# Clearing a 45 MB table behind the load of the features, in shorter runs and with a halt, and 32 gathers issued one stage earlier

## The chip, the cores and the metric

One core of one Trainium2 chip runs the whole program in one launch. Its engines work side by side and meet only at semaphores: TensorE (PE, with its weight loads PEld), VectorE (DVE), ScalarE (ACT), GpSimd (POOL) and SyncE (SP), and 16 DMA engines that serve the queues of SP, ACT and POOL together. The metric is device time in microseconds. The profile is one execution of its own.

## The reference

Two graph layers over 3125 nodes of 256 features and 50,000 edges, sorted by their target:

```python
h = relu(layernorm(x))
x = x + gat2(h, W1, a1, W2, a2, src, dst)       # two attention layers, 4 heads and 1 head
h = relu(layernorm(x))
x = x + ggnn(h, src, dst, edge_weight, edge_weight_n2, ...)

# one attention layer
z  = h @ W1.T ; es, ed = z . a_src, z . a_dst
al = softmax over the edges of one target of leaky(es[src] + ed[dst])
m  = segment_sum(al * z[src], dst)              # then elu, and the same again with W2

# gated graph layer
a_in  = segment_sum((hn @ W_in + b_in)[src] * iw, dst)
a_out = segment_sum((hn @ W_out + b_out)[dst] * ow, src)
```

The last sum runs against the order of the edges. The kernel computes it with dense blocks: a DRAM table `back` of 25 x 128 rows of 3625 numbers holds the weight of each (target, source) pair, must be zero before weights are written into it, and is read back late in the program.

## The kernel before

Nodes lie in NT = 25 tiles of TN = 125. Edges lie in chunks of 128, one "item" is a chunk cut by a tile of targets, and there are NI = 416 items. The code is written by hand for each engine: a block holds one instruction stream for each engine, streams meet at semaphores, and all engines wait for one another at the end of a block. What the change touches:

**First block** (lines 385 to 468). SP loads the edges, writes the records `rec_dst` (L392) and issues 4 of the 25 clears of `back` (`clear_back`, L349 to 352, one DMA of 128 runs of 14,500 bytes each, all from the SP queue). ACT loads the features `x_sb` (L467) in two DMAs with runs of 1024 bytes. DVE counts the edges of each tile (L281). A second, nearly empty block tests whether the edges must be sorted; they need not.

**Front block** (from L1508). SP issues the other 21 clears. DVE computes row statistics (`row_stats`, L664), then the item list (`find`), the key columns (`keys_v`), the fields of the items (`split`), 46 comparison steps (`early.all_vector`, L1399), `cells_v`, `all_done` and `close`. The last four instructions of `close` (L609) bring local row, index, weight and source tile of the items from PSUM; PE turned them just before (`turn`, L643). PE and ACT run the projection z = h W1 tile by tile (`project`), and after the last tile ACT stores all of z (L799, `whole_store`, 3.2 MB in runs of 1024 bytes). POOL runs `keys`, `fetch` (4 gathers of records, L615), `cells`, `spread_rows` and `firsts_out` (small DMAs that wait for one another), waits for all clears (`s_zero`) and for the cells (`s_cells`), and sends the first 168 columns of weights into `back` (`send_back`, L1485, one indirect DMA for each column). DVE, PE, ACT and SP meet at a fence, f3, then compute the softmax over edges (`edge_softmax`), whose last step is the ACT instructions L1012 and L1013. POOL isn't part of the fences.

**First aggregation** (`aggregate("ag1", ...)`, L1030). For each item POOL gathers 128 rows of z (L1058, one indirect DMA, ring of RB = 32 buffers), ACT scales two heads (L1076, L1078), DVE makes the selection (L1145), scales the other two heads (L1149) and adds the product to the accumulator (L1162), and PE multiplies (L1214). Beside it runs one comparison step for every 8 items (PE L1386 and L1392, DVE L1399). POOL takes its indices from a small copy that ACT makes for 8 items at a time (L1070), up to a turn of 32 items ahead. The loop of ACT makes the copy for the first 8 items of the next turn only behind the scaling of the first 16 items of the present one:

```python
for g in range(IXB):
    for k in range(g * G, (g + 1) * G):
        scale(i * UN + k, k % RB, i * (UN // RB) + k // RB)
    if g >= 1:
        indices(i + 1, g - 1)
indices(i + 1, IXB - 1)
```

A clear DMA is issued without any wait but for room in its queue. The functions that the change touches:

## Time and profile before

| | us |
|---|---|
| median of 3 runs | 2528.56 (2527.43 to 2531.32) |
| the profiled execution, its own time | 2526.37 |
| its span | 2524.1 |
| row statistics start | 84.85 |
| sending of weights (POOL) | 192.02 to 424.12 |
| first gather of the first aggregation | 432.39 |
| last gather of it | 953.82 |

Over the span PE is busy 1831.1 us, DVE 1597.8, POOL 1677.5, ACT 467.3. All times below count from the start of the span. In the views, a row of the timeline gives start, duration, engine, line, operation, what is written and read, how often, and in brackets the idle time before it with what ended it. "SPq" and "ACTq" are the DMA-issuing instructions; their duration is that of the issue, not of the transfer.

### The profile page before, as it was taken

What the parts mean: (1) busy time and instruction counts of PE and PEld (TensorE: products, weight loads), DVE (VectorE), ACT (ScalarE), POOL (GpSimd) and SP (SyncE); (2) the same over time, 40 slices, a digit from 0 to 9 for tenths busy, and PEclk for the clock granted to TensorE, in tenths of its full rate; (3) what the DMA queues carried; (4) which work ended last, traced back from release to release, by engine and by line L of the source; (5) the groups of instructions that cost most, each with busy time, mean ns of one, the idle gap of its engine ahead of it and who ended that gap; (6) DMA issues with size and microseconds to landing.
All of it is one profiled execution on the core that took longest, in us unless ns stands there. A gap on an engine that the chain in (4) does not pass through costs nothing. (4 is left out here: it accounts for less than half of the span.)

```text
span 2524.1 us, 44094 instructions
## 1 busy us (share of the span) xinstructions
PE 1831.1 (73%) x8957; PEld 1212.4 (48%) x8958; DVE 1597.8 (63%) x5135; ACT 467.3 (19%) x1860; POOL 1677.5 (66%) x1759
## 2 busy tenths in 40 slices
PE   0485771776676666461788988885389999999985
PEld 0245761444444444450333333333278778778752
DVE  3498995777777777682655555556455555555556
ACT  0310001555555555000000000001100000000024
POOL 2327776777777776776777777777676666666632
PEclk9995555778777878555666555565799999999999
DMA  9946860333333332790333333332355565555523
GB/s 343 426 136 147 161 126 13 105 106 106 105 105 105 107 105 58 205 238 1 100 104 106 104 105 105 104 105 73 108 184 176 185 198 182 173 195 195 167 87 116
DMA packets 141711, 351.51 MB, mean 139 GB/s; under 512 B 40221, under 2 KB 60885, under 8 KB 135112
## 3 DMA queue, kind: packets, MB, share of 16 engines
q0 software_dynamic: 73536, 166.29, 23.0%
q1 hardware_dynamic: 58336, 175.80, 22.0%
q10 hardware_dynamic: 9738, 8.49, 1.3%
q14 instruction: 88, 0.72, 0.1%
q8 instruction: 13, 0.21, 0.0%
HBM read 283.63 MB, written 66.82 MB: 139 GB/s over the span
## 5 line engine op out<-in xcount | busy, mean ns | idle before, releaser
L1058 POOL DMA_INDIRECT ag_rowb<-z_tab,ag_ixb x832 | 790.1, 950 | 269.1 <-issue 222.1
L1162 DVE TENSOR_TENSOR acc<-acc,bank 125x261 f32 (+2 forms) x1248 | 526.6, 422 | 478.3 <-PE bank L1210 434.5
L1210 PE MATMUL bank<-ag_rowb,ag_selb 128*125 128x257 f32 (+1 forms) x1664 | 694.2, 516 | 120.6 <-DVE ag_selb L1142 50.8
L1210 PEld LDWEIGHTS bank<-ag_rowb,ag_selb 128*125 128x125 f32 x1664 | 346.3, 238 | 450.3 <-DVE ag_selb L1142 269.1
L1058 POOL DMA_INDIRECT ag_rowb<-h_tab,ag_ixb x416 | 400.1, 962 | 194.8 <-issue 110.2
L1485 POOL DMA_INDIRECT back<-stage_bw,stage_bp x392 | 402.6, 1027 | 133.4 <-issue 122.5
L1918 PE MATMUL bank<-hb,block_in 125*125 125x257 f32 (+1 forms) x1450 | 375.1, 381 | 35.6 <-DMA block_in<-back 35.6
L1214 PE MATMUL bank<-ag_scl,ag_selb 128*125 128x261 f32 x832 | 295.6, 511 | 50.4 <-ACT ag_scl L1078 17.1
L1918 PEld LDWEIGHTS bank<-hb,block_in 125*125 125x125 f32 (+1 forms) x1450 | 272.6, 188 | 80.3 <-DMA block_in<-back 36.4
L1214 PEld LDWEIGHTS bank<-ag_scl,ag_selb 128*125 128x125 f32 x832 | 196.2, 252 | 131.5 <-DVE ag_selb L1145 66.2
L909 PE MATMUL bank<-s_part,es_sel_o 125*128 125x100 bf16 (+1 forms) x2496 | 155.8, 234 | 117.1 <-DVE es_e L891 48.5
L1078 ACT ACTIVATE ag_scl<-ag_rowb,w_all 128x64 f32<-128x64 f32 x832 | 237.9, 333 | 0.0
L1070 ACT ACTIVATE ag_ixb<-dst_index 128x8 int32 (+1 forms) x156 | 31.0, 204 | 1028.5 <-PE bank L1210 940.5
L909 PEld LDWEIGHTS bank<-s_part,es_sel_o 125*128 125x128 bf16 x2496 | 139.5, 124 | 126.4 <-issue 70.4
L1386 PE MATMUL bank<-key_part,ident_b 98*128 98x512 bf16 x297 | 93.8, 432 | 141.7 <-DVE match L1399 124.8
L1142 DVE TENSOR_SCALAR ag_selb<-col,dst_local,w_all 128x125 f32<-128x125 f32 x416 | 147.6, 355 | 35.8 <-PE bank L1210 35.4
L1142 DVE TENSOR_SCALAR ag_selb<-col,dst_local,dst_weight 128x125 f32<-128x125 f32 x416 | 148.2, 357 | 33.8 <-PE bank L1210 29.0
L1145 DVE TENSOR_SCALAR ag_selb<-col,dst_local 128x125 f32<-128x125 f32 x416 | 125.6, 302 | 58.3 <-PE bank L1214 45.5
L1149 DVE TENSOR_TENSOR ag_scl<-ag_rowb,w_all 128x128 f32<-128x128 f32 x416 | 119.3, 287 | 28.7 <-DMA ag_rowb<-z_tab,ag_ixb 25.9
L1076 ACT ACTIVATE ag_scl<-w_all 128x5 f32 (+1 forms) x416 | 85.8, 206 | 218.2 <-DMA ag_rowb<-z_tab,ag_ixb 176.2
L1399 DVE SCALAR_TENSOR_TENSOR match<-bank,key_col,upto 128x128 bf16<-128x128 f32 x392 | 123.1, 345 | 3.4 <-PE bank L1386 2.9
L1386 PEld LDWEIGHTS bank<-key_part,ident_b 98*128 (+1 forms) x297 | 22.5, 103 | 183.0 <-issue 158.3
(302 smaller groups left out, 1617.4 us busy)
## 6 DMA issues: line engine op xcount, KB each, us to landing
back<-zero SPq DMA_DIRECT2D x25, 1812.5 KB, 44.4
block_in<-back SPq DMA_DIRECT2D x25, 1812.5 KB, 8.5
es_rows_l<-row_local SPq DMA_DIRECT2D x104, 256.0 KB
es_rows_o<-row_other SPq DMA_DIRECT2D x104, 256.0 KB
ag_rowb<-z_tab,ag_ixb POOLq DMA_INDIRECT x832, 2.8
ag_rowb<-h_tab,ag_ixb POOLq DMA_INDIRECT x416, 2.8
back<-stage_bw,stage_bp POOLq DMA_INDIRECT x392
gate_tab<-base_res SPq DMA_DIRECT2D x25, 250.0 KB
```

The costliest lines, as they stand in the source:

```text
L909: nc.tensor.matmul(o, sel_o[0:TN, b, k * CH:(k + 1) * CH], s_part[:, m, 0:H * NT], start=(m == 0), stop=(m == 2))
L1058: nc.gpsimd.indirect_dma_start(rows[:, k % RB, 0:D], None, table, bass.IndirectOffsetOnAxis(ap=ix[:, k:k + 1], axis=0)).then_inc(s_rows[k ...
L1078: last = nc.scalar.activation(scaled[:, k % RING, h * HID:(h + 1) * HID], rows[:, k, h * HID:(h + 1) * HID], ACT.Copy, scale=w_all[:, bass ...
L1142: nc.vector.tensor_scalar(o, col[:, 0:TN], it["local"][:, bass.ds(n, 1)], weight[:, bass.ds(n, 1)], ALU.is_equal, ALU.mult).then_inc(s_sel, 1)
L1145: nc.vector.tensor_scalar(o, col[:, 0:TN], it["local"][:, bass.ds(n, 1)], None, ALU.is_equal).then_inc(s_sel, 1)
L1149: nc.vector.tensor_tensor(scaled[:, k % RING, HH * HID:D].rearrange("e (h o) -> e h o", o=HID), rows[:, k, HH * HID:D].rearrange("e (h o) ...
L1162: nc.vector.tensor_tensor(o, o, bank[k % BANKS][0:TN, 0:W], ALU.add).then_inc(s_added, 1)
L1210: nc.tensor.matmul(o[:, 0:W], sel[:, k % RING, :], rows[:, k, 0:W], start=True, stop=True).then_inc(s_product, 1)
L1214: nc.tensor.matmul(o[:, 0:W], sel[:, k % RING, :], scaled[:, k % RING, :], start=True, stop=True).then_inc(s_product, 1)
L1399: return nc.vector.scalar_tensor_tensor(match[:, b, k, :], bank[4 + b][:, k * CH:(k + 1) * CH], key_col[:, bass.ds(j, 1)], upto[:], ALU.is ...
L1485: nc.gpsimd.indirect_dma_start(back, bass.IndirectOffsetOnAxis(ap=stage_bp[:, h, k:k + 1], axis=0), stage_bw[:, h, k:k + 1], None).then_in ...
L1918: last = nc.tensor.matmul(bank[4][0:TN, 0:HW], block_in[0:high, b, t * TN:(t + 1) * TN], hb[0:high, t * HW:(t + 1) * HW], start=(t == 0), ...
```

## The change

- The clears become 125 DMAs of 128 runs of 2900 bytes (RUN = 725 numbers) where there were 25 with runs of 14,500 bytes. 25 are issued in the first block, behind a new wait for both DMAs of `x_sb`; 50 at the start of the front block; then SP waits until z is stored, and issues the last 50. SP waits for all 125 before the fence f3, and POOL before it sends weights, as before.
- The turning of the item fields (PE `turn`) and their copies (DVE, the new `land`) are moved ahead of the comparison steps, with the index first and a copy of the first 32 indices into `ahead_ix`; the turning of the cells (`cells_t`) goes behind them.
- POOL moves `firsts_out` forward, waits for the index and for the store of z, and issues the first 32 gathers of the first aggregation into `ahead_rows` before it waits for clears and cells and sends weights.
- The aggregation takes those buffers over and its POOL stream starts at the second turn.

```diff
+RUN = NB * TN // 5
...
-        zero = sb("zero", [128, NB * TN], F32, first_scope)
-        FIRST_ZEROS = 4
+        zero = sb("zero", [128, RUN], F32, first_scope)
+        CLEARS = NT * NB * TN // RUN
+        FIRST_CLEARS, CLEARS_AHEAD = CLEARS // 5, CLEARS * 3 // 5
...
                     sp.wait_ge(s_blank, 1)
-                    clear_back(sp, 0, FIRST_ZEROS)
+                    sp.wait_ge(s_x, 32)
+                    clear_back(sp, 0, FIRST_CLEARS)
                     sp.wait_ge(s_rd, 16)
...
+            def land(dve, s_landed):
+                c = Chain(dve, sem(name + "_c4"))
+                v = nc.vector
                 dve.wait_ge(s_tr, 1)
...
+                for b, to in ((1, it["index"]), (0, it["local"]), (2, it["weight"]), (3, high)):
+                    c(v.tensor_copy(to[:].rearrange("e (p q) -> e q p", q=IQ),
+                                    bank[b][:, 0:NI].rearrange("e (q p) -> e q p", q=IQ)))
+                    if b == 1:
+                        c(v.tensor_copy(ahead_ix[:], it["index"][:, 0:AHEAD]))
+                        dve.sem_inc(s_landed, 1)
+                dve.sem_inc(s_landed, 1)
...
-                        turn(0, True)
+                        if ahead is None:
+                            turn(0, True)
                         with pool.Fori(1, NI // UN) as i:
                             turn(i)
...
-                @block.sync
-                def _(sp):
-                    clear_back(sp, FIRST_ZEROS, NT)
...
+                    @block.sync
+                    def _(sp):
+                        clear_back(sp, FIRST_CLEARS, CLEARS_AHEAD)
+                        sp.wait_ge(flow.s_stored[0], 32)
+                        clear_back(sp, CLEARS_AHEAD, CLEARS)
...
                         find(dve)
                         keys_v(dve)
                         split(dve)
+                        land(dve, s_landed)
                         early.all_vector(dve)
...
-                        cells_t(pe)
+                        keys_taken(pe)
+                        turn(pe)
                         pe.wait_ge(flow.s_taken, NT + 2)
                         early.all_tensor(pe)
-                        cells_taken(pe)
-                        turn(pe)
+                        pe.wait_ge(s_landed, 2)
+                        cells_t(pe)
...
                         spread_rows(pool)
+                        firsts_out(pool)
+                        pool.wait_ge(s_landed, 1)
+                        pool.wait_ge(flow.s_stored[0], 32)
+                        for k in range(AHEAD):
+                            nc.gpsimd.indirect_dma_start(ahead_rows[:, k, 0:D], None, z_tab,
+                                                         bass.IndirectOffsetOnAxis(ap=ahead_ix[:, k:k + 1], axis=0)).then_inc(s_ahead[k], 16)
...
-                    firsts_out(pool)
-                    pool.wait_ge(s_zero, 16 * NT)
+                    pool.wait_ge(s_zero, 16 * CLEARS)
                     pool.wait_ge(s_cells, 1)
                     send_back("bk1", pool, 0, part1)
+                @block.sync
+                def _(sp):
+                    sp.wait_ge(s_zero, 16 * CLEARS)
+
                 fence(block, "f3")
```

AHEAD is 32. The rest of the diff opens and closes buffers at other places, so that the new ones outlive the front block.

## Rows read from the trace of the kernel before

**Rows 1.** Waits of DVE, first 420 us: who, for whom, total, times, longest
```profile
DVE stats L664 <- DMA x_sb<-in_x: 53.2, 1, 53.2
```
**Rows 2.** Timeline of the first block and start of the next, several engines
```profile
11.90 17.29 ACTq L467 DMA_DIRECT2D x_sb<-in_x  x2
14.04 84.55 SPq L351 DMA_DIRECT2D back<-zero  x25
31.54 0.14 DVE L441 CAST disorder<-falls 1x1 int32<-1x1 f32 x1
35.67 0.77 POOL L1280 DMA_DIRECT2D bk_row<-rec_dst  x1 [31.32 <-POOLq L143]
```
**Rows 3.** DMA queues, 14 to 19 us: packets, MB, share of 16 engines
```profile
q10 hardware_dynamic: 1209, 1.24, 111.7%
```
**Rows 4.** DMA queues, 30 to 50 us (q1 is SP's, q10 ACT's)
```profile
q1 hardware_dynamic: 551, 7.05, 82.8%
q10 hardware_dynamic: 548, 0.56, 7.9%
```
**Rows 5.** DMA packets and SP's queue, 85 to 100 us
```profile
DMA packets 496, 6.42 MB, mean 428 GB/s; under 512 B 53, under 2 KB 53, under 8 KB 53
q1 hardware_dynamic: 496, 6.42, 101.1%
```
**Rows 6.** ACT's DMA queue, 142 to 144 us, and then 136 to 158 us
```profile
q10 hardware_dynamic: 709, 0.73, 105.8%
...
q10 hardware_dynamic: 3154, 3.20, 59.7%
```
**Rows 7.** The page's DMA issues: count, KB each, median us from issue to landing
```profile
back<-zero SPq DMA_DIRECT2D x25, 1812.5 KB, 44.4
```
**Rows 8.** Timeline of the front block: ACT, POOL, DVE
```profile
136.35 9.57 ACTq L799 DMA_DIRECT2D z_tab<-acc  x2
...
133.30 0.69 POOL L619 DMA_DIRECT2D tile_tab<-id_tcol_i  x1 [0.98 <-POOL bk_a L1317]
...
161.64 2.17 POOL L1325 DMA_DIRECT2D first_i<-first_tab  x4 [1.42 <-DMA first_tab<-bk_firsts_i]
...
188.75 0.85 DVE L1348 COPY cell<-bank 128x392 f32<-128x392 f32 x1
...
192.02 0.21 POOL L1480 COPY stage_bp<-back_at 128x28 int32<-128x28 int32 x1 [28.21 <-DVEq L1425]
...
196.75 0.21 DVE L814 CAST s_part<-s_tab 125x100 bf16<-125x100 f32 x1 [0.69 <-DVEq L154]
```
**Rows 9.** Timeline, end of the front block and start of the aggregation
```profile
423.16 0.96 POOL L1485 DMA_INDIRECT back<-stage_bw,stage_bp  x1 [0.30 <-issue]
...
423.47 0.94 ACT L1013 ACTIVATE w_all<-dst_weight 128x416 f32<-128x416 f32 x1
...
432.39 1.00 POOL L1058 DMA_INDIRECT ag_rowb<-z_tab,ag_ixb  x1 [8.27 <-ACT ag_ixb L1070]
...
438.59 0.21 ACT L1076 ACTIVATE ag_scl<-w_all 128x5 f32 x1 [6.74 <-DVEq L1134]
...
441.85 5.74 PE L1214 MATMUL bank<-ag_scl,ag_selb 128*125 128x261 f32 x16
```
**Rows 10.** The gathers of the aggregation: durations (min, median, max), first and last start
```profile
L1058 POOL DMA_INDIRECT ag_rowb<-z_tab,ag_ixb x416: 942/946/1209, 432.4 to 953.8; - x139
```
**Rows 11.** Waits of ACT, 460 to 960 us
```profile
ACT ag_scl L1076 <- DMA ag_rowb<-z_tab,ag_ixb: 170.8, 298, 1.1
```
**Rows 12.** Timeline of PE: comparison steps, one for every 8 items, one left out
```profile
480.94 0.82 PE L1386 MATMUL bank<-key_part,ident_b 98*128 98x512 bf16 x3 [1.46 <-DVE match L1399]
492.64 1.27 PE L1386 MATMUL bank<-key_part,ident_b 98*128 98x512 bf16 x3 [2.10 <-DVE match L1399]
501.40 0.82 PE L1386 MATMUL bank<-key_part,ident_b 98*128 98x512 bf16 x3 [2.10 <-DVE match L1399]
...
521.20 1.46 PE L1386 MATMUL bank<-key_part,ident_b 98*128 98x512 bf16 x3 [1.36 <-DVE match L1399]
```

More of the change, by code:

```diff
@@ L644, in turn @@
                 pe.drain().then_inc(s_tr, 1)
-            return find, split, close, fetch, spread_rows, turn
+            return find, split, close, land, fetch, spread_rows, turn
         def row_stats(block, name, done=None, ready=None):
@@ L1029, in aggregate @@
                 ix = sb(name + "_ixb", [128, UN], I32, scope)
-                rows = sb(name + "_rowb", [128, RB, D + 1], F32, scope)
+                rows = sb(name + "_rowb", [128, RB, D + 1], F32, scope) if ahead is None else ahead[0]
+                if ahead is not None:
+                    held.extend(s_rows)
                 sel = sb(name + "_selb", [128, RING, TN], F32, scope)
@@ L1366, in cells_t @@
                 pe.drain().then_inc(s_tr2, 1)
-            def taken(pe):
-                pe.wait_ge(s_ev, 2)
-            return keys, cells, firsts_out, vector, cells_v, tensor, cells_t, taken
+            return keys, cells, firsts_out, vector, cells_v, tensor, cells_t, keys_taken
         class Matches:
@@ L1539, in build @@
                 row_stats(block, "st1", s_norm, s_x)
-                keys, cells, firsts_out, keys_v, cells_v, keys_t, cells_t, cells_taken = back_cells(block, scope)
+                keys, cells, firsts_out, keys_v, cells_v, keys_t, cells_t, keys_taken = back_cells(block, scope)
                 early = Matches("bm1", 0, EARLY)
```

34 lines of the change are left out of this document (20 added, 14 removed).

## The prediction

> **What bounds the kernel now.** I read the waits of DVE over the front first. There the reader is to see one wait of 53.2 us for the features, far longer than any other [rows 1]: the row statistics, and all that follows, begin at 84.85 us, though the load was issued at 11.90 [rows 2]. The DMA queues say why. Alone, the load moves 1209 packets of 1 KB in 5 us, 242 a us [rows 3]. Beside the clears the two queues take turns packet by packet, 548 against 551, and a clear's packet is 14,500 bytes [rows 4], so the features get 27 packets a us. Second, the end of the front block: POOL's last sending DMA starts at 423.16 and ACT's last instruction at 423.47 [rows 9], two chains of one length. POOL's began to send at 192.02, after 28.2 us in which it waited for DVE [rows 8]. Third, the first aggregation. 416 gathers go out from 432.39 to 953.8 [rows 9, 10], one in 521.4/415 = 1.257 us, and ACT waited 298 times, 170.8 us in all, for one to land [rows 11]: it runs at the pace of POOL's issue.
>
> **The change, part by part.** The sum is made against the profiled execution, 2526.37 us, of which the span is 2524.1. The median of the three runs is 2.2 us above it.
>
> *The load of x.* 3125 packets, of which some 1350 are done by 19.0 us (1209 of [rows 3] and the first 140). The other 1775 at 242 a us take 7.3, the records (784 KB at 428 GB/s [rows 5]) 1.9, and I add 2.5 for uneven engines and the way to the semaphore: x lands at **31 us**, from 29 to 38 (the upper end if it has a thin tail as the store of z, which took from 136 to 158 us [rows 6]).
>
> *One clear.* 128 runs on 16 engines are 8 packets each. A 14,500-byte packet costs 16 x 15 x 1.011 / 443 = 0.548 us of its engine (496 less 53 small ones [rows 5]), a 1024-byte one 16 x 2 x 1.058 / 709 = 0.048 [rows 6]. The straight line between them gives 0.117 for 2900 bytes, so a clear takes 8 x 0.117 and a semaphore, **0.95 us** (390 GB/s). Bounds: 0.87 at the old rate of 428 GB/s [rows 5], and 1.50 at the 248 GB/s of the load of x [rows 3], which is the nearest to a price for short runs in a bad case. I take the middle value since it rests on both packet sizes. All 125 take 119 us; the old ones took 106.
>
> *The first block.* SP now stands in the wait for x, and behind it are 25 clears and the end of the block, which all engines await. In flight are about ten clears: one landed 44.4 us after its issue [rows 7], at 4.35 us for one. So the 25th is issued when some 15 or 16 have landed: 31 + 2 + 15.5 x 0.95 = 48. Before, the block ended on DVE's 31.54 + 0.14 and the next began 3.5 us later [rows 2]. So the front block begins at 51.5 instead of 35.2, and as x is there, the statistics start at **51.7 instead of 84.85, 33 us earlier**. What stood between 35 and 85 us (POOL's keys, 23 us from 35.67) now lies beside the statistics and the first tiles; PE wants the keys some 24 us into the block, which just holds.
>
> *DVE and PE in the front.* `turn` and `land` move ahead of the comparisons, four copies of 0.9 us and one small one, 4 to 7 us there for DVE with the wait for PE, and leave the end. `cells_t` on PE now stands behind the last comparison, so the copy of the cells, at 188.75 before [rows 8], waits about 1 us for it. DVE reaches f3 115.5 us after the start of the statistics, 111.2 before: at 167. This is covered by the clears, below, with 19 us to spare.
>
> *SP's clears.* The 50 behind the first 25 keep the DMA engines busy until about 107. The store of z is issued 51.5 us behind the statistics as before [rows 2, 8], at 103.5, and takes 21 us, as from 136.35 to 158 [rows 6, 8], with a few clears still ahead of it: z is stored at 124.5. What SP holds back for it: 50 clears, its own later waits and thus f3. They take 47.5 us. The 32 gathers fall into this stretch. Each has 8 packets of 1 KB on each engine, 0.4 us of all engines, 13 in all. Then **all clears have landed at 124.5 + 47.5 + 13 + 1 = 186 us**. Before, that was over at about 143. This wait takes the place of the removed one: it is new on the path, for POOL (`s_zero`) and, through SP, for f3.
>
> *POOL.* `spread_rows` began 48.5 us behind the statistics (133.30) and `firsts_out` was over near 166 [rows 8], 81 behind. Now the keys come 7 us later beside the statistics than they did, so 84 to 88 behind: at 138 at the latest 142. z (124.5) and the index (110) are there. 32 gathers x 1.257 = 40 us, to **178**. Queued behind them are the waits for clears and cells and the sending. So POOL starts to send at 186 instead of 192.0, **6 us earlier**: the 33 us are given back to the clears, and POOL's new 40 us fit into the time it has to wait anyway (if the clears weren't there, it would send at 178). From there nothing is changed: 168 DMAs, 232.1 us to 424.1 [rows 8, 9], and 7.2 us to the next block. f3 comes at 186.5, where DVE stood at it at 196, so ACT ends at about 414 and POOL at 418; POOL is last. The aggregation's block starts 6 us earlier.
>
> *The aggregation.* The first 32 rows are there. It can't save 40 us: ACT's and DVE's first scaling waits for the clearing of the accumulator until 438.6, 7 us into the block [rows 9], and POOL, which starts at the second turn, needs indices that ACT copies behind its 16th item. ACT can be 8 items ahead of PE, whose 8 items took 5.74 us from 441.85 [rows 9], so that copy comes 16 to 18 us into the block. From there 384 gathers: 17.5 + 383 x 1.257 = 499 us into the block for the last one; before, 953.8 - 431.3 = 522.5. **23 us less.** This needs PE, DVE and ACT to be faster than POOL once they have rows. Comparison steps (one for 8 items) stood 11.7, 8.8 and twice 9.9 us apart [rows 12]; the 8.8 follows the stall of a turn, when rows had piled up. At that pace a turn takes 11.7 + 3 x 8.8 = 38.1 us against POOL's 40.2, so it holds, with 5% to spare. Bounds of the gain: 30 (POOL held by nothing but the first scaling) and 3 (the steps of 9.9 are the consumers' own pace).
>
> **Sum:** -6 - 23 = -29; 2526.4 - 29 = 2497.4, and with the 2.2 us of the median **2499 us**.
>
> **Rivals.**
> *A, clears no bound.* If 2900-byte runs go at 428 GB/s and z, with almost nothing ahead of it, is stored in 16 us, the clears end at 186 - 10 - 5 = 171, and POOL's gathers (178) set the start of the sending: -14, with -23 this is -37, 2491. With a 3 us earlier x and the full 30 it is 2480. For it: 14,500-byte runs hold 428. Against: the 1 KB store peaked at 363 GB/s [rows 6]. The Trainium skill, DMA: Bandwidth & Descriptors, section Specifications, states that line rate needs only 512 bytes or more for a transfer, which is this case; the 363 of our 1 KB rows doesn't bear it out in full.
> *B, the aggregation gives nothing.* PE and DVE are as slow as POOL: -6 - 3, 2519. For it: two of four steps stood at 9.9 although DVE's waits there are short. Against: the 8.8, and ACT's waits [rows 11].
> *C, clears somewhat dearer.* At 363 GB/s, the best of the 1 KB packets [rows 6], one takes 1.02 us, all 125 take 9 more; with an x at 38, 7 more: -29 + 9 + 7 = -13, 2515. The Trainium skill, same page, section Measured (HBM→SBUF, 128 partitions, SWDGE, issued from GpSimd), advises DMAs of 1 MiB or more: 341 GB/s at 1 MB, 138 at 64 KB. These clears shrink from 1.8 MB to 0.36, so by that rule one would take at least 1.09 us, an estimate, and the sum would be 2499 + 17 = 2516 or worse. Against it: queued back to back, ten in flight, the fixed part of each is hidden.
> *D, slower than before.* Short runs go at the rate of the load of x, 248 GB/s, 1.50 us: 125 x 0.55 = 69 us later, the clears land at 255, POOL sends 63 us later than before and the aggregation gives back 23: 2568. It turns into a loss from 29/125 = 0.23 us more for a clear, 1.18 us or 314 GB/s. For it: short runs have shown that rate once. Against: that was a read, and the write of z in 1 KB runs was faster.
>
> **How the numbers follow.** Forecast 0.45; A 0.22; B 0.12; C 0.12; D 0.09. The forecast's own range, from x (2 us less, 4 more), clears (6 either way) and the copy of indices (5 either way), is 2487 to 2511. The overall range reaches to A's lower end and B's and C's upper: 2478 to 2522, which leaves out D and the edges. 0.2% is 5 us, about what a measurement of this kernel can tell from no change. Faster by more than that: 0.86 (the forecast, A, C and most of B); same: 0.05 (the edge of B and C); slower: 0.09 (D).
>
> **What would show it.** The statistics start near 52 us; the last clear lands near 186, and the first copy for the sending stands right behind it, with POOL's wait ended by a clear and not by DVE; SP's wait ahead of f3 is long, DVE idles for some 19 us there; the aggregation's second turn starts its gathers 16 to 18 us into the block and ends them near 499. Wrong would be: statistics later than 60 (x has a tail, or the queue is shorter than ten clears), a sending that waits for nothing after the gathers (A), steps that stay 10 us apart with ACT no longer waiting for rows (B), clears more than 1.18 us apart (D).

## The result, and the profile after

The change makes the kernel 5 us faster, not 29. Its median is 2522.4 us (2518.0 to 2527.9, 20 runs) beside 2527.6 us for the kernel before in the same comparison (2523.8 to 2541.1, 20 runs): ratio 0.9974, 95% interval 0.9963 to 0.9984. The profiled execution has a span of 2521.0 us; before it was 2524.1. The forecast was 2499 us, its range 2478 to 2522.

First the start of the front. This is the timeline of the changed kernel, first block and start of the next (start, duration, engine and line, names, in brackets the idle time before it and what ended that):

```profile
31.15 31.88 SPq L357 DMA_DIRECT2D back<-zero  x34
31.59 0.14 DVE L447 TENSOR_SCALAR falls<-bank 1x1 f32<-1x1 f32 x1
...
56.65 0.77 POOL L1297 DMA_DIRECT2D bk_row<-rec_dst  x1 [54.72 <-POOLq L144]
59.63 2.71 DVE L678 BATCH_NORM_STATS2 stats<-x_sb  x8 [27.71 <-issue]
```

Against [rows 2] the features are there at 31 us, as forecast, and the clears begin then. POOL's first instruction of the front block stands at 56.65 (before 35.67), and the statistics begin at 59.63 instead of 84.85: 25 us earlier, where 33 were forecast.

The DMA queues from 35 to 51 us, with nothing but clears in flight (packets, MB, share of 16 engines):

```profile
DMA packets 2215, 5.73 MB, mean 358 GB/s; under 512 B 241, under 2 KB 241, under 8 KB 2215
...
q1 hardware_dynamic: 2215, 5.73, 104.2%
```

The engines are full and move 358 GB/s, where the long runs gave 428 [rows 5]. A clear is 371 KB, so it costs 1.04 us of all engines, not 0.95.

The stretch in which the front was to be won, in slices of 10 us (from:to, length, PE busy, granted clock of TensorE as a share of full speed, busy share of the DMA engines, GB/s):

```profile
110.00:120.00 10.00, 6.02 (x34) 0.87 1.06 350
120.00:130.00 10.00, 10.00 (x50) 0.50 0.91 212
130.00:140.00 10.00, 10.00 (x50) 0.50 0.20 57
140.00:150.00 10.00, 10.00 (x51) 0.50 0.99 310
150.00:160.00 10.00, 10.00 (x50) 0.50 1.04 358
...
180.00:190.00 10.00, 3.82 (x26) 0.50 1.03 384
190.00:200.00 10.00, 0.00 (x0) 0.50 1.03 373
200.00:210.00 10.00, 0.00 (x0) 0.50 0.29 110
```

Two things are to be seen. The store of z, issued at 112.5, ends in a thin tail, and SP holds the last 50 clears back until 137.6; for ten microseconds the engines are a fifth busy. And they are then full until about 204. PE's comparisons meanwhile run at half the clock.

POOL's side in two views, first its timeline where the gathers ahead and the sending begin and where the aggregation's second turn begins and ends:

```profile
157.31 1.05 POOL L1600 DMA_INDIRECT ahead_rows<-z_tab,ahead_ix  x1 [5.80 <-DMA first_i<-first_tab]
...
205.11 0.20 POOL L1496 COPY stage_bp<-back_at 128x28 int32<-128x28 int32 x1 [7.99 <-DMA back<-zero]
...
438.32 0.96 POOL L1501 DMA_INDIRECT back<-stage_bw,stage_bp  x1 [0.30 <-issue]
...
464.43 0.99 POOL L1074 DMA_INDIRECT ahead_rows<-z_tab,ag_ixb  x1 [25.14 <-DVE ag_scl L1167]
...
946.29 0.95 POOL L1074 DMA_INDIRECT ahead_rows<-z_tab,ag_ixb  x1 [0.30 <-issue]
```

and then the waits of DVE from 30 to 220 us (who, for whom, total, times, longest):

```profile
DVE stats L678 <- issue: 27.7, 1, 27.7
DVE s_part L828 <- SPq L155: 15.8, 1, 15.8
```

POOL's sending starts 13 us **later** than in [rows 8] (205.11 against 192.02), held by the last clear, and its last DMA 15 us (438.32 against 423.16 in [rows 9]). The aggregation's block starts at 446.7 instead of 431.3, 15.4 us late. It then gives back 23 us: its last gather is at 946.29, against 953.8 in [rows 10]. So the aggregation did what was forecast, and the front lost 15 us where it should have won 6. From there to the end the 7.5 us shrink to 3 in this pair of traces.

### The profile page after: what moved, and what is told of

Same layout as the page of the kernel before. It is cut to its first block and busy times, and to the rows that moved or that the text cites. A ratio compares the mean times of both kernels' runs of the same rounds, so it can differ in the third digit from the quotient of the medians.

```text
span 2521.0 us, 44208 instructions
## 1 busy us (share of the span) xinstructions
PE 1856.3 (74%) x8957; PEld 1215.9 (48%) x8958; DVE 1592.0 (63%) x5135; ACT 453.2 (18%) x1860; POOL 1682.6 (67%) x1759
## 5 line engine op out<-in xcount | busy, mean ns | idle before, releaser
L1228 PE MATMUL bank<-ag_rowb,ag_selb 128*125 128x257 f32 (+1 forms) x1664 | 704.8, 522 | 104.3 <-DVE ag_selb L1160 43.4
L1074 POOL DMA_INDIRECT ag_rowb<-z_tab,ag_ixb x416 | 394.0, 947 | 134.6 <-issue 121.5
L1074 POOL DMA_INDIRECT ahead_rows<-z_tab,ag_ixb x384 | 366.1, 954 | 141.8 <-issue 96.6
L1232 PE MATMUL bank<-ag_scl,ag_selb 128*125 128x261 f32 x832 | 287.5, 499 | 55.4 <-DVE acc L1180 17.7
L1232 PEld LDWEIGHTS bank<-ag_scl,ag_selb 128*125 128x125 f32 x832 | 190.5, 245 | 134.3 <-DVE ag_selb L1163 65.2
L1095 ACT ACTIVATE ag_scl<-ahead_rows,w_all 128x64 f32<-128x64 f32 x832 | 237.8, 333 | 0.0
L1402 PE MATMUL bank<-key_part,ident_b 98*128 98x512 bf16 x297 | 115.4, 518 | 124.7 <-DVE match L1415 101.3
L1415 DVE SCALAR_TENSOR_TENSOR match<-bank,key_col,upto 128x128 bf16<-128x128 f32 x392 | 124.8, 345 | 15.4 <-PE bank L1408 12.6
L1167 DVE TENSOR_TENSOR ag_scl<-ahead_rows,w_all 128x128 f32<-128x128 f32 x416 | 119.0, 286 | 13.6 <-DMA ahead_rows<-z_tab,ag_ixb 12.0
```

Source lines behind the costliest of these rows:

```text
L1074: nc.gpsimd.indirect_dma_start(rows[:, k % RB, 0:D], None, table, bass.IndirectOffsetOnAxis(ap=ix[:, k:k + 1], axis=0)).then_inc(s_rows[k ...
L1095: last = nc.scalar.activation(scaled[:, k % RING, h * HID:(h + 1) * HID], rows[:, k, h * HID:(h + 1) * HID], ACT.Copy, scale=w_all[:, bass ...
L1167: nc.vector.tensor_tensor(scaled[:, k % RING, HH * HID:D].rearrange("e (h o) -> e h o", o=HID), rows[:, k, HH * HID:D].rearrange("e (h o) ...
L1228: nc.tensor.matmul(o[:, 0:W], sel[:, k % RING, :], rows[:, k, 0:W], start=True, stop=True).then_inc(s_product, 1)
L1232: nc.tensor.matmul(o[:, 0:W], sel[:, k % RING, :], scaled[:, k % RING, :], start=True, stop=True).then_inc(s_product, 1)
L1415: return nc.vector.scalar_tensor_tensor(match[:, b, k, :], bank[4 + b][:, k * CH:(k + 1) * CH], key_col[:, bass.ds(j, 1)], upto[:], ALU.is ...
```

## The experiments

The change and the eighteen runs in one table (medians; ratios to the kernel before on the same chip). The last column is the start of the first sending DMA, 1.3 us behind POOL's first copy; in the kernel before it is 193.3.

| run | edit | us | ratio | 95% interval | POOL sends at |
|---|---|---|---|---|---|
| the change | | 2522.4 | 0.9974 | 0.9963 to 0.9984 | 206.4 |
| x_first | before, clears behind x | 2504.3 | 0.9895 | 0.9870 to 0.9921 | 169.1 |
| no_halt | change, no halt | 2522.9 | 0.9975 | 0.9961 to 0.9989 | 204.9 |
| long_runs | change, 14.5 KB runs | 2508.5 | 0.9911 | 0.9886 to 0.9937 | 190.9 |
| none_first | change, no clear in block 1 | 2524.8 | 0.9984 | 0.9968 to 1.0000 | 206.7 |
| gathers_only | change, clears as before | 2528.2 | 1.0000 | 0.9985 to 1.0015 | 213.6 |
| x_first_short | x_first, 2.9 KB runs | 2529.8 | 1.0003 | 0.9987 to 1.0019 | 194.1 |
| long_16 | long_runs, 16 gathers | 2497.0 | 0.9875 | 0.9850 to 0.9900 | 175.2 |
| long_16_no_halt | long_16, no halt | 2512.3 | 0.9934 | 0.9909 to 0.9959 | 192.2 |
| short_16 | change, 16 gathers | 2510.7 | 0.9932 | 0.9911 to 0.9952 | 192.0 |
| long_16_later | long_16, no clear in block 1 | 2500.5 | 0.9888 | 0.9868 to 0.9908 | 180.7 |
| long_32_spread | long_runs, gathers in POOL's waits | 2494.9 | 0.9869 | 0.9847 to 0.9890 | 181.0 |
| after_again | the change | 2525.9 | 0.9998 | 0.9987 to 1.0009 | 209.4 |
| short_24 | change, 24 gathers | 2522.7 | 0.9987 | 0.9978 to 0.9995 | 203.0 |
| direct_edges | change, edges direct | 2519.0 | 0.9969 | 0.9957 to 0.9981 | 201.7 |
| long_16_direct | long_16, edges direct | 2494.8 | 0.9876 | 0.9859 to 0.9893 | 175.6 |
| after_c | the change | 2514.6 | 0.9967 | 0.9955 to 0.9979 | 198.0 |
| short_16_c | change, 16 gathers | 2512.8 | 0.9954 | 0.9940 to 0.9968 | 192.4 |
| long_24_direct | 24 gathers, 14.5 KB, direct | 2491.7 | 0.9873 | 0.9858 to 0.9888 | 176.6 |

The runs x_first to none_first shared one chip, gathers_only to long_16_no_halt a second, short_16 to long_32_spread a third, after_again to long_16_direct a fourth, and the last three a fifth. A trace is of one execution and can lie off the median: that of long_16 took 2490.3 us, that of after_c 2522.1, that of x_first_short 2525.6.

**1. The order alone (x_first).**

```diff
 # before.py, first block, SP
                     sp.wait_ge(s_blank, 1)
+                    sp.wait_ge(s_x, 32)
                     clear_back(sp, 0, FIRST_ZEROS)
```

> The kernel before with one wait added: SP waits for both loads of x ahead of its four first clears, which keep their 14,500-byte runs; all else is as before. Theory (the order of the load and the clears is worth most of the change's front gain, and the short runs are not needed for it): x lands at 31 us, block 1 ends near 34, the statistics start near 41 instead of 84.9, the store of z is issued near 93 beside clears that are still going (they take 106 us and end near 146) and lands near 150, DVE copies the cells near 148 to 160, POOL sends from about 155, some 37 us earlier than before; the first aggregation stays at 521 us from its first to its last gather. The time is about 2490 us. Rival 1 (z stored beside the long clears is starved as x was, 27 packets a us, and SP's f3 waits for it until 158 or later): 2500 to 2510. Rival 2 (what is won in the front is given back later, as the change's own gain seemed to be): within 5 us of the kernel before, 2527.

2504.3 us. One line added to the kernel before gains 24 us, five times what the whole change does. The second rival falls. The first has the time right, but not what the sending waits for; the theory's 2490 missed by 14. POOL's waits from 30 to 220 us show what held it:

```profile
POOL stage_bp L1481 <- DVEq L1426: 22.4, 1, 22.4
```

POOL is ready and waits 22.4 us for DVE, whose comparisons went from 98.7 to 164.3: 66 us instead of 51 before. PE, granted clock, DMA share and GB/s in this kernel:

```profile
90.00:100.00 10.00, 6.11 (x30) 0.97 1.01 424
100.00:110.00 10.00, 10.00 (x50) 0.50 1.02 380
...
160.00:170.00 10.00, 6.92 (x44) 0.50 0.56 185
```

and in the kernel before:

```profile
140.00:150.00 10.00, 8.01 (x64) 1.00 1.02 281
...
170.00:180.00 10.00, 8.06 (x64) 1.00 0.01 2
180.00:190.00 10.00, 7.11 (x59) 0.95 0.00 0
190.00:200.00 10.00, 2.68 (x16) 0.50 0.01 1
```

The comparisons of the kernel before ran at 2.4 GHz, these at 1.2, and PE is then busy all the time: it and no longer DVE sets the pace.

The half clock is not the whole of the 14 us, though. The DMA queues of x_first from 160 to 170 us (q1 is SP's, q10 ACT's):

```profile
q10 hardware_dynamic: 1507, 1.51, 48.0%
q1 hardware_dynamic: 32, 0.33, 8.4%
```

The last clears are written here and end at 164.6 us, where the theory had 146; that is 3 us ahead of POOL's first copy (167.88), so a faster DVE would have met the clears. And half of z is still to be written. The store, issued at 94.6, was starved as the first rival says, but nothing in the front waited for it: DVE came out of `close` and passed f3 at 172.61 after a wait of 0.7 us.

**2. The run length (long_runs, x_first_short).**

```diff
 # long_runs, from the change (25 clears: 5, 10 and 10)
-RUN = NB * TN // 5
+RUN = NB * TN
 # x_first_short, from x_first: 125 clears of 2900-byte runs, 4 in the first block
-zero = sb("zero", [128, NB * TN], F32, first_scope)
+zero = sb("zero", [128, RUN], F32, first_scope)
...
```

> The changed kernel with 25 clears of 14,500-byte runs instead of 125 of 2900 bytes, 5 of them in the first block, 10 in the front ahead of the wait for z, 10 behind it. Theory (short runs cost 1.04 to 1.08 us each instead of the 0.87 that the long runs' rate gives, and their issue holds SP in block 1): five clears are issued within 3 us, so block 1 ends near 36 instead of 52.7 and the statistics start near 43 instead of 59.6; the first 15 clears are through by 31 + 15 x 4.35 = 97, the store of z (issued near 96) lands near 120, the last ten at 120 + 44 + 13 (gathers) = 177, and the sending starts between 178 and 185 by POOL's 40 us of gathers: 22 us less than the changed kernel, 2500. Rival (the runs' length is no matter; the issue in block 1 alone is): the sending starts near 190, 2507. Rival (gathers of 1 KB beside clears of 14,500 bytes are starved as x was, 27 packets a us): the 32 gathers take 8 x 32 / 1.7 = 150 us of their queue and the sending starts after 200, 2520 or more.

> The kernel before with the wait for x ahead of its clears, as in the run with that edit alone (2504.3 us), and its clears made of 125 of 2900-byte runs, four in the first block. Theory (a short clear costs 1.06 us of all engines, so 125 take 133 us instead of 106, and they hold the sending): the clears land at 31 + 133 + 9 for z + 3 = 176 instead of about 166, POOL sends from 178 instead of 169.1, and the time is 2513, 9 us more than with long runs. Rival (short runs let the packets of z and POOL's small loads through sooner, and that makes up for them): z stored 10 us earlier, the sending still waits for DVE's cells at 168: 2504. Rival (short runs cost what I predicted, 0.95 us): clears land at 162, 2504 too.

The long runs take the changed kernel to 2508.5 us, 14 less; the theory said 22 less, with the sending at 178 to 185. It came at 190.9, straight behind the 32nd gather (188.69): with the clears out of the way, POOL's gathers are the bound, and they started at 149.4, 11 us later than that working had them, behind the small loads of `firsts_out`. The first rival (the length is no matter, only the issue in the first block is) had these very numbers, 190 and 2507; but none_first, below, takes that issue away with short runs and gains nothing, so the length does matter. Nor is it the chip: no_halt and none_first, with short runs on the chip of long_runs, took 2522.9 and 2524.8. The other way round costs more than expected: x_first with short runs loses all of its gain (2529.8, theory 2513), with POOL waiting for the last clear:

```profile
POOL stage_bp L1482 <- DMA back<-zero: 56.3, 1, 56.3
```

The run length alone is worth 14 us in one setting and 25 in the other (by the ratios, as both pairs cross chips, 16 and 27). The DMA queues from 60 to 80 us, in x_first and then in none_first, show the rates beside the same small loads:

```profile
DMA packets 825, 8.37 MB, mean 418 GB/s; under 512 B 137, under 2 KB 137, under 8 KB 291
```

```profile
DMA packets 2757, 7.14 MB, mean 357 GB/s; under 512 B 384, under 2 KB 384, under 8 KB 2756
```

**3. The 25 clears in the first block (none_first, long_16_later).**

```diff
-        FIRST_CLEARS, CLEARS_AHEAD = CLEARS // 5, CLEARS * 3 // 5
+        FIRST_CLEARS, CLEARS_AHEAD = 0, CLEARS * 3 // 5
```

> The changed kernel with none of its clears in the first block: 75 of 2900-byte runs in the front ahead of the wait for z, 50 behind it. Theory (SP's issue of 25 clears in block 1 holds everyone at the block's end, 21 us of pure delay): block 1 ends near 32 and the statistics start near 42 instead of 59.6, the 75 clears are through at 36 + 75 x 1.06 = 115, the store of z is issued near 94 and lands near 125 to 130, the last 50 land near 195, POOL's gathers run from 140 to 180, the sending starts near 196 instead of 205.1: 9 us less, 2513 us. Rival (the clears' total is what counts and they start no earlier, so nothing is won): the sending starts at 205, 2522.

The rival holds: 2524.8, no gain. The statistics began at 36.53 instead of 59.63,

```profile
36.53 1.73 DVE L678 BATCH_NORM_STATS2 stats<-x_sb  x5 [4.44 <-PEq L144]
```

and z was issued 22 us earlier, but among clears that were still queued: SP resumed clearing at 138.2 us, against 137.6 in the changed kernel. POOL then waited 25.2 us for the last clear and sent at 206.7. This is the clearest single result: **in the changed kernel the whole front before the sending hides under the DMA engines' work**, and a start 23 us earlier buys nothing. (The first clear did go out 4.4 us later, at 35.54 instead of 31.15.)

> The kernel with long runs and 16 gathers ahead (2497.0 us) with none of its clears in the first block: 15 behind the block's end, 10 behind z. Theory (the clears that are queued at the end of block 1 hold up the loads of instructions, so the engines start the front block 5.3 us behind the last issue instead of 3.4 us and DVE's first statistics 3.6 us behind that instead of 1.0): the statistics start at 36.5 instead of 43.3, all of POOL's, PE's and DVE's front runs 7 us earlier, DVE's cells come at 167, but the clears start 4 us later and land at about 173, which then sets the sending at 174 instead of 175.2: 2496, no change that can be told. Rival (the clears have slack, DVE's cells alone set the sending): 168, 2490. Rival (z is issued 7 us earlier into a queue of long packets and starved): the last ten clears and the sending come later, 178, 2500.

With long runs it gives 2500.5, 3.5 us more than long_16, but across chips, and the intervals of the two ratios (0.9888 and 0.9875) overlap: no gain is shown, and no sure loss. In the trace the statistics began at 36.1 as expected, but the clears landed near 179 rather than 173, and the sending came at 180.7. These are near the last rival's numbers; its reason, z issued at 88.2 into a queue of long packets and starved, is not shown apart from the clears' later start.

**4. The halt (no_halt, long_16_no_halt).**

```diff
                         clear_back(sp, FIRST_CLEARS, CLEARS_AHEAD)
-                        sp.wait_ge(flow.s_stored[0], 32)
                         clear_back(sp, CLEARS_AHEAD, CLEARS)
```

> The changed kernel without SP's wait for the stored z between its 75th and its 76th clear; nothing else is changed. Theory (the DMA engines stand nearly idle for some 10 us in the thin tail of the store of z, and clears would fill it): the clears land 5 to 15 us earlier than 204, near 195, z is stored later than 137.5 (145 to 150, the clears take turns with it), POOL's gathers ahead are delayed by the same (start 157 either way, since the index gates them), they end 196 to 200, and the sending starts near 199 instead of 205.1: 2516 us, 6 us less than the changed kernel. Rival (the halt costs nothing, as the store needs the engines' time anyway): 2522, no change. Rival (z starved by the clears, POOL's gathers wait for it): the sending starts at 215 or later, 2530.

> As the kernel with long runs and 16 gathers ahead, without the halt of the clears for z. Theory: the clears land at about 163 instead of 174, DVE's cells come at 171, so the sending starts at 171 to 173 if POOL's gathers begin at 152 (POOL's small loads wait some 4 us longer beside long packets, as in the run with x first alone: 18.7 against 13.6 us for one of them): 2495, and this would be the fastest of all. Rival (z and POOL's small loads, starved by the long packets, start the gathers at 160 or later): the sending from 181, 2504.

With short runs the halt makes no difference (2522.9): the clears fill the tail, but z's packets and POOL's small loads wait among them, POOL's gathers start at 163.6 instead of 157.3, and the two cancel. With long runs the same wait is worth 15 us (2497.0 against 2512.3, same chip). Without it POOL waits, 100 to 215 us:

```profile
POOL ahead_rows L1598 <- DMA z_tab<-acc: 24.6, 1, 24.6
```

So the rival was right there and the hoped-for 2495 wrong: 1 KB packets that take turns with 14,500-byte ones are starved, as x was in [rows 4].

**5. The gathers (gathers_only, long_16, short_16, short_24, long_32_spread).**

```diff
 # gathers_only, from the change: long runs, no halt, and
-                    sp.wait_ge(s_x, 32)
-        FIRST_CLEARS, CLEARS_AHEAD = CLEARS // 5, CLEARS * 3 // 5
+        FIRST_CLEARS, CLEARS_AHEAD = 4, CLEARS
 # 16 gathers ahead; POOL issues items 16 to 31 at the start of the aggregation
-                        for k in range(AHEAD):
+                        for k in range(TURN):
...
-                        if ahead is None:
-                            turn(0, True)
+                        turn(0, True, 0 if ahead is None else TURN)
```

> The change without what it does to the clears: 25 of 14,500-byte runs, four of them in the first block and not behind x, the other 21 ahead of the store of z as in the kernel before, no halt. Left are the 32 gathers ahead, the moved copies and the late fences. Theory (the 40 us of gathers stand on POOL's path ahead of the sending, which was at 192.0 with 28 us of waiting for DVE, and the aggregation gives back 23 us whatever the front does): features at 84.9 as before, POOL's gathers from about 167 to 206, sending from 207, 15 us later than before, end near 440; the aggregation's last gather 499 us into its block: 8 us less than before, 2519. Rival (the short runs and the halt cost nothing against the old clears, only the gathers are to blame for the change's small gain): the same as the changed kernel, 2522, with the sending at 205. Rival (without the new clears the gathers gain their full 23 us, the sending isn't held): 2505.

2528.2, no gain alone, where 2519 was expected. The sending came at 213.6 and not at 207, since DVE's comparisons again took 66 us (141.5 to 207.6), here too at half clock. POOL's first copy is 20 us later than in the kernel before (212.3 against 192.0): its last wait, 6.3 us for DVE, comes of the slower comparisons, the other 14 of the gathers. That eats the 23 us.

> The changed kernel with 14,500-byte runs (25 clears) and 16 gathers ahead instead of 32; POOL issues the other 16 of the first turn at the start of the aggregation's block. Theory (gathers beyond the 17 us that POOL waits for DVE's cells stand on the path, and the aggregation can't use more than 16 rows before its second turn anyway): gathers from 149.4 to 169.5, the sending from 176 (clears landed at about 174) instead of 190.9 with 32; the aggregation's last gather 1.5 + 400 x 1.257 = 504 us into its block instead of 499: 2508.5 - 15 + 5 = 2498. Rival (the consumers stall for rows in the first turn, as they start with 16 and use 16 in 17 us): the last gather at 510, 2504. Rival (the sending is held by clears behind the halt until 185): 2508.

2497.0, near the theory's 2498: the sending at 175.2, and the last gather 502 us into its block. POOL's waits in this kernel, 100 to 215 us, are small and even:

```profile
POOL id_prev L644 <- DMA edge_tab<-id_rows: 12.9, 1, 12.9
...
POOL stage_bp L1495 <- DVEq L1440: 5.9, 1, 5.9
```

> The changed kernel with 16 gathers ahead instead of 32, its short clears and its halt kept. Theory (in the changed kernel the clears set the start of the sending and POOL's gathers only fit under them, so fewer gathers win what they no longer take from the DMA engines, 16 x 0.4 us, and lose 5 us in the aggregation): the last clear lands at 197, the sending starts near 199 instead of 205.1, the last gather stands 504 us into its block instead of 499: 2522 - 6 + 5 = 2521. Rival (the 32 gathers hold the sending in the changed kernel as they do with long runs, 190.9 against 175.2): the sending starts 15 us earlier, 2512.

The same edit in the changed kernel gave 2510.7, the rival's number, and that made me doubt the account so far, since its POOL still waited 15.5 us for a clear. But this was on another chip than the changed kernel. So I took one step of eight on one chip, and both kernels on another:

> The changed kernel with 24 gathers ahead. Theory (the clears hold the sending, each gather costs the DMA engines 0.4 us, and the aggregation takes no more than 16 rows before its second turn): the sending 3 us earlier than with 32 on the same chip, the last gather 501 us into its block: 3 us less than the changed kernel on this chip. Rival (gathers are on POOL's path at 1.257 us each, as the step from 32 to 16 seemed to say with 12 us): 6 to 10 us less. Rival (that step was the chip's): the same within 2 us.

> The changed kernel with 16 gathers ahead, beside the changed kernel on one chip. Theory (by the step from 32 to 24, 3.2 us for 8 gathers, with the clears as the bound): 5 to 7 us less than the changed kernel here. Rival (12 us for 16, as across chips): 11 to 13 less.

Eight gathers fewer give 3.2 us (2525.9 to 2522.7), sixteen fewer give 1.8 (2514.6 to 2512.8). That misses the 5 to 7 expected for sixteen too, but the rival's 11 to 13 by more: the 12 us were mostly the chip's. (The traced executions of this pair lie 9.3 us apart, since that of after_c was the slowest of its six.)

> The changed kernel with long runs and all 32 gathers ahead, POOL issuing them inside its waits for small loads, from the moment when z is stored: 5 behind the loads of edges, 7 behind the store of the firsts, 20 behind the loads of the firsts. Theory (POOL waits 6.2, 8.3 and 7.6 us for these loads, and gathers fit in there at no cost, so that POOL is ready at 170 and DVE's cells at 174 set the sending): the first gather at 125, the last at about 166, the sending at 175 to 178 (the clears, 6 us behind for the 16 more gathers, land at 175), the aggregation's last gather 499 us into its block instead of 501 with 16 ahead: 2493 to 2497, as the kernel with 16 or a little less. Rival (the small loads queue behind the gathers on POOL's DMA queue and each wait grows by the time of the gathers ahead of it): POOL ready at 185, 2505.

2494.9. Here POOL issues 5, 7 and 20 gathers between its small loads. All 32 fit into POOL's waits (the first at 123.7, the last at 169.2), but the clears then land later, and POOL waits 9.6 us for them (sending at 181.0, not 175 to 178).

**6. The chip (after_again, after_c).** The changed kernel again, unaltered, on two more chips.

> The changed kernel, unaltered, on the chip of the three runs below it, since the runs so far were on different chips and the comparison of 32 with 16 gathers crossed them. Theory: 2522 as before, clears of 2900-byte runs at 1.04 to 1.09 us each, the sending at 205. Rival (the 12 us between the changed kernel and its variant with 16 gathers were the chip's and not the gathers'): here it takes 2511 to 2516, and the clears land 8 us earlier.

> The changed kernel unaltered, on the chip of the two runs below it. Theory (short clears are faster on some chips than on others, and it is these chips that moved the changed kernel between 2522 and 2526 and its variant with 16 gathers to 2511): somewhere from 2514 to 2526, and 5 to 7 us above the variant with 16 gathers on the same chip. Rival (16 gathers fewer are worth 12 us on any chip): 11 to 13 us above it.

2525.9 and 2514.6, while the kernel before took 2525.3 and 2523.9 there: the change was worth 0 us on one chip and 9 on the other. SP's queue from 35 to 51 us, clears alone, on the first (after_again, short_24) and then on the second (after_c, short_16_c):

```profile
q1 hardware_dynamic: 2149, 5.53, 104.2%
...
q1 hardware_dynamic: 2219, 5.74, 103.9%
```

```profile
q1 hardware_dynamic: 2385, 6.15, 103.6%
...
q1 hardware_dynamic: 2406, 6.19, 103.7%
```

In 16 us that is 346 and 359 GB/s on the one, 384 and 387 on the other, with the same clears. On the faster chip SP resumed clearing at 130.5 us instead of 139.8, and the sending started straight behind the gathers, at 198.0 instead of 209.4:

```profile
195.83 0.94 POOL L1600 DMA_INDIRECT ahead_rows<-z_tab,ahead_ix  x1 [0.31 <-issue]
196.78 0.22 POOL L1496 COPY stage_bp<-back_at 128x28 int32<-128x28 int32 x1
```

These two traces show the earlier start, not the whole of the 11 us between the medians: that of after_c took 2522.1 us and that of after_again 2527.2, 5 apart, and in the former the 168 sends took 236.1 us instead of 232.0.

**7. The stall in z's tail (direct_edges, long_16_direct, long_24_direct).**

```diff
-                for i, q, s in ((0, IQ - 1, CH - 1), (1, 0, 0)):
-                    pool.dma_start(edge_tab[i:i + 1, :]..., f[:, q, s, 0:1])
...
-                pool.dma_start(prev[1:IP, 0:1], edge_tab[0:1, 0:IP - 1]...)
-                pool.dma_start(prev[0:IP - 1, 1:2], edge_tab[1:2, 1:IP]...)
...
+                pool.dma_start(prev[1:IP, 0:1], f[0:IP - 1, IQ - 1, CH - 1, 0:1])
+                pool.dma_start(prev[0:IP - 1, 1:2], f[1:IP, 0, 0, 0:1])
...
```

> The changed kernel, in which the two columns of 104 four-byte words that POOL stores in edge_tab and loads again go from partition to partition directly, in two DMAs instead of four. Theory (four to eleven us after the issue of those stores, in every trace, packets of 1 KB and 2900 bytes that take 50 to 140 ns take 1 to 6 us each, and the DMA engines lose 5 to 9 us, in the changed kernel in the tail of the store of z; the four-byte words in DRAM do that): no packet over 1 us between 120 and 140 us, z stored at 129 instead of 137.5, POOL's firsts out 12 us earlier, the last clear landed at 195, the sending from 197 instead of 205: 2514. Rival (row_local and row_other or the load of the tiles do it): the stall stays, z is stored at 137, and the time is 2522.

2519.0, 6.9 us less than the changed kernel on the same chip (the theory had 8 less, from 2522). SP resumed clearing at 133.7 instead of 139.8. The slices from 120 to 140 us, first in after_again, then in direct_edges (no engine, clock, DMA share, GB/s):

```profile
120.00:130.00 10.00, 0.50 0.99 257
130.00:140.00 10.00, 0.50 0.22 29
```

```profile
120.00:130.00 10.00, 0.50 1.01 294
130.00:140.00 10.00, 0.50 0.61 217
```

In the first, the engines are "busy" at 257 GB/s and then almost empty. The stall is shorter without the round trip through DRAM, not gone. That the four-byte words are its cause is supported by this, not isolated: POOL's gathers also began 13 us earlier (141.8). And without this edit the last packet of z ended at 127 us in after_c and short_16_c, on another chip, against 133 here and 139 in after_again, so the tail differs by as much for other reasons. The Trainium skill, DMA: Bandwidth & Descriptors, section Specifications, states that a transfer under 512 bytes is done as read-modify-write; whether that is what holds up the others no run here shows.

> The kernel with long runs and 16 gathers ahead (2497.0 us) with the same direct copies of the edges. Theory: z was stored at 122 there with hardly a stall, so only POOL gains, 13 us, in waits that DVE's cells at 174 cover; the sending stays at 174 to 175 and the time at 2495 to 2497. Rival (the clears, which land near 174 as well, come 3 us earlier and DVE too): 2492.

> Long runs, direct copies of the edges and 24 gathers ahead. Theory: with 16 of them POOL waited 19.6 us for DVE's cells, so eight more (10 us) fit in, the clears land 3 us later, near 172, the sending stays at 175 to 176, and the aggregation's last gather is 500.5 us into its block instead of 502: 2492 to 2494, 2 us less than with 16, near the edge of what can be told. Rival (the clears come to be the bound): 2496.

2494.8 and 2491.7: with long runs POOL's earlier readiness and clears that landed 3 us sooner (170.2 against 173.2 in long_16) gain nothing that can be told, since DVE's cells set the sending (175.6 and 176.6, POOL waiting 19.6 and 14.2 us for them). The last is the fastest kernel of this study on its chip, 32 us below the kernel before (ratio 0.9873). long_32_spread (0.9869), long_16 (0.9875) and long_16_direct (0.9876) can't be told from it.

What wasn't tried: leaving out the last 50 clears, to read their price directly, since the sends and later reads need the table's zeros.

## Why the prediction was right and wrong

*Right.* **x lands at 31 us**: 31.15. **The clears become the new wait** for POOL and, through SP, for f3: 8.0 us on POOL, 15.8 on DVE. That these lengths are near the forecast's 8 and 19 is luck: POOL finished its gathers 19 us late (197, forecast 178), as did the clears, and DVE came to f3 23 us late (189.7, forecast 167). **The gathers cost the DMA engines little**: from SP's resuming to POOL's first copy went 208.2 - 139.8 = 68.4 us with 32 and 201.7 - 137.4 = 64.3 with 24, 0.5 us a gather (forecast 0.4). **The aggregation gives 23 us**: the second turn's gathers start 464.43 - 446.7 = 17.7 us into the block (forecast 17.5) and end 499.6 us in (499). PE, DVE and ACT kept POOL's pace, (946.29 - 464.43)/383 = 1.258 us a gather. Rival B falls with that.

*Wrong: the step "one clear, 0.95 us" and with it "all clears have landed at 186 us".* They landed near 204, 18 us late. Alone, 5.73 MB in 16 us are 15.4 clears, 1.04 us each; with POOL's gathers beside them it is (204 - 137.6 - 32 x 0.4) / 50 = 1.07 us. Times 125 that is 11 to 15 of the 18 us; the rest are the empty stretches around the store of z. The straight line between a 14,500-byte and a 1 KB packet had put 2900 bytes at 0.117 us, and the trace's records of the 1974 clear packets that began in those 16 us show what it lacked: the median is 0.115, but a quarter took more than 0.127 and a tenth more than 0.167, so the mean is 0.134. The sum had no term for this tail, and what makes it no run shows. That the DMAs are smaller and more numerous, apart from their runs, wasn't tried; the 241 packets under 512 bytes took 1% of the engines' time.

This is rival C's mechanism, at or above its price of 1.02, and C's 2515 was nearer than the forecast. The Trainium skill, DMA: Bandwidth & Descriptors, section Measured (HBM→SBUF, 128 partitions, SWDGE, issued from GpSimd), advises transfers of 1 MiB or more, which the prediction turned into an estimate of at least 1.09 us and 2516. The traces stay somewhat below it: 1.04 to 1.07 us here, and 0.97 on the chip of after_c (384 GB/s). That page's section Specifications has line rate from 512 bytes on; the traces don't bear it out for these writes: 346 to 387 GB/s at 2900 bytes against 418 to 428 at 14,500.

*Wrong, same path: the timing of the z store.* It was issued at 112.5, not 103.5, and stored at 137.6, not 124.5. The front block began late (56.1, forecast 51.5): SP issued a clear every 0.91 us in steady pace, so the 25th stood at 51.6, not 48, and from there to the block it was 4.5 us, not 3.5. And the front's first statistics came 3.5 us behind the block's start, not 0.2: DVE's wait is put down to issue, and it is 1.0 us (36.53 against 35.54) where no clear is in flight. The store took 25 us, not 21, with its tail thin for ten microseconds. In the forecast's chain this is 13 of the 18 us, and the 50 clears with the gathers, 66 us instead of 61.5, the other 5. But none_first showed that the 9 us of a late issue cost nothing in themselves, as z issued 22 us earlier was stored no sooner; what counts is the sum of the DMA engines' work and their empty stretches from 31 us on. I had worked that path as a chain of events, z stored and then 50 clears, where a balance of bytes would have been the safer sum.

*Wrong, and hidden by the clears: POOL ready for its gathers at 138 to 142.* They began at 157.3. Counted from the statistics that is 98 us, not 84 to 88. `spread_rows` began 55 behind them, as forecast (48.5 and 7), but from there it took 43 us instead of 33: the small DMAs of `firsts_out`, now beside clears, made POOL wait 6.9 and 5.8 us, the first of these 1.4 before [rows 8].

*Wrong and harmless here: DVE's 115.5 us from the statistics to f3.* It took 205.5 - 15.8 - 59.6 = 130.1, since the comparisons took 66 us at half clock. The clears' cover hid this; where the cover is thinner (x_first, long_16), it is the bound, with the clears 3 and 1 us ahead of it.

*What I didn't weigh.* The question was put as the change against the kernel before; the forecast's rivals had none in which the **order** was worth 24 us and the **run length** took it away again. The step "14,500-byte to 2900-byte runs" was priced, but not against its use: it was there to let z and POOL's loads through, and the halt already did that (15 us with long runs, 0 with short). One of the two would do, and the halt is the cheaper.

## What to carry to other kernels

Where a bulk transfer is moved under a critical path, add up the DMA engines' whole work from the first byte to the consumer that waits for the last, at the rate of the run length that it will have; as long as that sum is the later one, an earlier start of everything else buys nothing. To keep a bulk transfer from starving a small one, ordering them (long packets halted by one semaphore) was the cheaper way here, and chopping the bulk into short runs the dearer. Work put into an engine's idle time is free only up to the length of that idle time: 16 gathers were; 32 in one piece cost some 10 us once the clears no longer covered them.

## What the runs showed of the hardware that I had not expected

- The rate of 2900-byte writes differed by chip: 346, 353 and 359 GB/s from 35 to 51 us in three traces of one chip (after_again, direct_edges, short_24), 384 and 387 in two of another (after_c, short_16_c). The changed kernel's time went with it, 2525.9 and 2514.6 us, while the kernel before, with its 14,500-byte runs, moved by 1.4 us between the same two chips.
- TensorE's granted clock in the same 184 comparisons was 1.00 in the kernel before and 0.50 in each of the 19 other traces, whether they began at 99, 117 or 141 us, and this took 15 us. Before the fall PE had been at work on the projection for some 45 us both in x_first and in gathers_only, where it had stood idle from 60 to 90 us as in the kernel before, which worked on to 180 us without a fall. So these rows don't say what decides. The kernel before may do it as well: of its 24 runs beside after_again, 22 had a mean clock of 0.756 to 0.767 and took 2521.6 to 2527.6 us, two had 0.751 and 0.752 and took 2533.6 and 2536.4. No trace of one of those was taken, so that is an inference.
- With clears queued at the end of a block, the engines' first instructions of the next come later: DVE's first statistics 2.3 to 4.2 us behind the block's start in the 15 traces with clears of either length in flight, 0.9 to 1.0 in the three without (none_first, long_16_later, and x_first_short, whose four short clears had landed), the wait put down to issue or to PE. That the loads of instructions queue behind the clears would explain it, and wasn't tested apart.
